# The norms of 512 rows without TensorE's three products into an unused bank: a decoder on eight Trainium2 cores

## The chip, the cores and the metric

The kernel runs on the 8 cores of one Trainium2 chip, cores 0 to 3 on one die and 4 to 7 on the other. Two sequences of 512 tokens are worked on; four cores compute the same sequence, each with its own copy, and each hands back one quarter of it. The cores don't talk to each other. A core has TensorE (PE, matmuls; PEld is its weight load), VectorE (DVE), ScalarE (ACT), GpSimd (POOL) and SyncE (SP, which issues the transfers). The metric is the time on the device of the slowest core, in microseconds.

## The reference

A decoder of four layers in float32, on x of (2, 512, 128), each sublayer behind a norm:

```python
x = x + L0_attn(_layernorm(x))          # causal, 16 heads of 8
x = x + L0_xattn(_layernorm(x), ctx)    # 77 context rows
x = x + L0_ffn(_layernorm(x))           # 8 experts, best 6, and a shared one
x = x + L1_attn(_layernorm(x))          # relative bias, best 32 scores
x = x + L1_xattn(_layernorm(x), ctx)
x = x + L1_ffn(_layernorm(x))           # 8 experts, best 2
x = x + L2_attn(_layernorm(x))          # gated recurrence
x = x + L2_xattn(_layernorm(x), ctx)    # inside: 2 layers, each 3 rmsnorms, rotary, 16 heads of 64; a last rmsnorm
x = x + L2_ffn(_layernorm(x))           # ternary weights
x = x + L3_attn(_layernorm(x))          # state space
x = x + L3_xattn(_layernorm(x), ctx)
x = x + L3_ffn(_layernorm(x))

def _layernorm(x, axis=-1, eps=1e-05):
    m = jnp.mean(x, axis=axis, keepdims=True)
    v = jnp.var(x, axis=axis, keepdims=True)
    return (x - m) / jnp.sqrt(v + eps)
```

## The kernel before

A core holds its sequence as four tiles of 128 tokens x 128 channels in on-chip memory (`x_sb`). The program is a chain of blocks, and at the end of a block every engine waits for the others. A norm is one block (`normalise`), and so is each piece of the stage behind it (projections, attention, experts). The order within a block is written out by hand with semaphores.

A norm of 512 rows (`tiles` = 4) goes so. VectorE makes the statistics of the four tiles: with the mean taken off by L159 to L164, for an rmsnorm by L169 to L173. GpSimd raises them to the power -1/2 (L195). VectorE scales the rows (L136 or L138), with GpSimd taking the last tile of a norm that takes the mean off, ScalarE two tiles of an rmsnorm (L228). TensorE transposes each tile as its rows come (L218), into banks 0 and 1; ScalarE (L233) and VectorE (L187, L189) copy the halves out to `xn_t`, which the next block multiplies. Before it waits for rows, TensorE multiplies a constant 128x512 tile by the identity into bank 7, `WARM` = 3 times (L213). Nothing reads the outcome. A float32 product of 512 columns stands in the records as two MATMULs; a transpose stands as one.

15 norms do this, numbered here in the order in which they run. Norms 1 to 8 are at 6.7, 118.1, 138.4, 173.5, 467.1, 519.7, 593.8 and 607.2 us on core 0; they take the mean off. Norms 9 to 15 are the rmsnorms at 613.9, 770.1, 840.6, 856.7, 1013.7, 1083.6 and 1101.3 us. Norm 8 is followed by norm 9 with nothing between them. Behind norm 1 stands the causal attention, behind 2 a context attention, behind 3 the experts of layer 0, behind 4 the attention with the best scores, behind 5 a context attention, behind 6 the experts of layer 1, behind 7 the recurrence. Behind 9 and 12 stand rotary projections and self attention, behind 10 and 13 rotary projections and context attention, behind 11 and 14 a feed-forward, behind 15 a last projection. Two later norms of 512 rows have other matmuls in the products' place (`beside`), and the last two norms have one tile; these four have no such products.

Of the kernel before, what the change touches and what calls it, by code (L numbers as in the profile page):

```python
# [24 lines left out]
TB = T // P  # L25
# [6 lines left out]
ROUND = 12582912.0  # L32
WHOLE = 1.5 * 2.0 ** 34
BARS = (-(2.0 ** 111), -(2.0 ** 100), 2.0 ** 80)
WARM = 3


class Signal:
# [21 lines left out]
class Chain:  # L60
# [6 lines left out]
    def link(self, eng, ins):  # L67

        self.count += 1
        ins.then_inc(self.sem, 1)  # L70
        eng.wait_ge(self.sem, self.count)
# [50 lines left out]
def normalise(core, src, ident, mean_free=True, weight=None, keep_rows=None, loads=(), tiles=TB, prefetch=None,  # L122
              also_pool=None, beside=None):

    nc, sig = core.nc, core.sig

    others = [] if tiles == 1 else [tiles - 1] if mean_free else [1, 3]  # L130
    by_dve = [t for t in range(tiles) if t not in others]

    def scale_row(eng, t):

        if mean_free:
            return eng.tensor_scalar(core.xn[:, t, :], src[:, t, :], core.mv[:, t, 0:1], core.rstd[:, t:t + 1],  # L136
                                     ALU.subtract, ALU.mult)
        return eng.tensor_scalar(core.xn[:, t, :], src[:, t, :], core.rstd[:, t:t + 1], None, ALU.mult)  # L138

    def wait_rows(eng, n):  # L140

        eng.wait_ge(sig["norm_rows"].sem, sig["norm_rows"].at(sum(t < n for t in by_dve)))
        if any(t < n for t in others):
            eng.wait_ge(sig["act_done"].sem, sig["act_done"].at(sum(t < n for t in others)))

    with nc.Block() as block:
        if prefetch is not None:
            @block.sync
            def _(sp):
                prefetch(sp)  # L150

        @block.vector
        def _(dve):
            link = core.dve_chain.link
            for s, v in loads:
                dve.wait_ge(s, v)
            if mean_free:
                for t in range(tiles):
                    last = nc.vector.bn_stats(core.stats[:, t, :], src[:, t, :])  # L159
                link(dve, last)  # L160
                for t in range(tiles):
                    last = nc.vector.bn_aggr(core.mv[:, t, :], core.stats[:, t, :])
                link(dve, last)
                nc.vector.tensor_scalar(core.spread[:, :tiles], core.mv[:, :tiles, 1], 1e-5, None, ALU.add).then_inc(  # L164
                    sig["norm_stats"].sem, sig["norm_stats"].step())
            else:

                for t in range(tiles):
                    last = nc.vector.tensor_tensor_reduce(  # L169
                        out=core.xn[:, t, :], in0=src[:, t, :], in1=src[:, t, :], scale=1.0 / C, scalar=0.0,  # L170
                        op0=ALU.mult, op1=ALU.add, accum_out=core.spread[:, t:t + 1])
                link(dve, last)
                nc.vector.tensor_scalar(core.spread[:, :tiles], core.spread[:, :tiles], 1e-16, None, ALU.max).then_inc(  # L173
                    sig["norm_stats"].sem, sig["norm_stats"].step())

            dve.wait_ge(sig["norm_scale"].sem, sig["norm_scale"].at(1))
            for t in by_dve:
                scale_row(nc.vector, t).then_inc(sig["norm_rows"].sem, sig["norm_rows"].step())
            if keep_rows is not None:
                wait_rows(dve, tiles)  # L180
                nc.vector.tensor_copy(keep_rows[:], core.xn[:])
            if tiles > 1:

                dve.wait_ge(sig["norm_turned"].sem, sig["norm_turned"].at(2))
                half, turned = core.xn_t[:, tiles * P // 2:tiles * P], core.bank[1][:, :tiles * P // 2]
                if weight is None:
                    nc.vector.tensor_copy(half, turned)  # L187
                else:
                    nc.vector.tensor_scalar(half, turned, weight, None, ALU.mult)  # L189

        @block.gpsimd
        def _(pool):

            pool.wait_ge(sig["norm_stats"].sem, sig["norm_stats"].at(1))
            nc.gpsimd.tensor_tensor(core.rstd[:, :tiles], core.spread[:, :tiles], core.minus_half[:, :tiles],  # L195
                                    ALU.pow).then_inc(sig["norm_scale"].sem, sig["norm_scale"].step())
            if mean_free and others:

                pool.wait_ge(sig["norm_scale"].sem, sig["norm_scale"].at(1))
                for t in others:  # L200
                    scale_row(nc.gpsimd, t).then_inc(sig["act_done"].sem, sig["act_done"].step())
            if also_pool is not None:
                also_pool(pool)

        @block.tensor
        def _(pe):
            for sem, value in loads:
                pe.wait_ge(sem, value)
            if beside is not None:
                beside[0](pe)  # L210
            for _ in range(WARM if tiles == TB and beside is None else 0):

                nc.tensor.matmul(core.bank[7][:], ident, core.warm, start=True, stop=True)  # L213
            for t in range(tiles):
                wait_rows(pe, t + 1)
                half = 2 * t // tiles if tiles > 1 else 0
                at = t * P - half * tiles * P // 2
                ins = nc.tensor.transpose(core.bank[half][:, at:at + P], core.xn[:, t, :], ident)  # L218
                if t == tiles - 1 or 2 * (t + 1) == tiles:
                    ins.then_inc(sig["norm_turned"].sem, sig["norm_turned"].step())  # L220

        @block.scalar
        def _(act):
            if not mean_free and others:

                act.wait_ge(sig["norm_scale"].sem, sig["norm_scale"].at(1))
                for t in others:
                    nc.scalar.activation(core.xn[:, t, :], src[:, t, :], ACT.Copy, scale=core.rstd[:, t:t + 1]).then_inc(  # L228
                        sig["act_done"].sem, sig["act_done"].step())

            act.wait_ge(sig["norm_turned"].sem, sig["norm_turned"].at(1))
            n = tiles * P // (2 if tiles > 1 else 1)
            nc.scalar.activation(core.xn_t[:, :n], core.bank[0][:, :n], ACT.Copy if weight is None  # L233
                                 else ACT.Identity, scale=1.0 if weight is None else weight)
            if beside is not None:
                beside[1](act)
    core.end_region()
# [2685 lines left out]
```

## Time and profile before

| | us |
|---|---|
| median of 2 runs | 1211.55 (1209.09 to 1214.01) |
| profiled execution | 1212.83 |
| its span, slowest core (core 0) | 1211.0 |
| spans of the other cores | 1194.1 to 1200.3 |

The span runs from the first to the last instruction of a core. A profile gives each engine's instructions with start and duration, and the clock that TensorE was granted: 1.00 is the full 2.4 GHz, 0.50 the half of it, 1.2 GHz. "Idle before, releaser" behind an instruction is how long its engine had nothing to do and what ended that. PEq is TensorE's own sequencer, such as a block's end.

### The profile page before, as it was taken

How to read it: one execution, taken by the hardware profiler on the slowest of the kernel's cores; microseconds unless marked ns; L12 is line 12 of the kernel's file. 1: busy time of each engine (PE TensorE's matmuls, PEld its weight loads, DVE VectorE, ACT ScalarE, POOL GpSimd, SP SyncE). 2: the span in 40 equal slices, each digit the busy share in tenths (PEclk: the TensorE clock that was granted, in tenths of full speed). 3: DMA queues.
4: the chain of work that ended last, by engine and by line, in shares of the span. 5: the costliest groups of instructions: out<-in, count | busy, mean ns of one | idle time of the engine just before them, and what ended most of it. 6: DMA issues, size and time to landing. Idle time of an engine off the chain costs nothing. (4 is left out here: it accounts for less than half of the span.)

```text
span 1211.0 us, 15596 instructions; the slowest of 8 cores (1194.1 to 1211.0 us)
## 1 busy us (share of the span) xinstructions
PE 1011.0 (83%) x4903; PEld 551.7 (46%) x4927; DVE 720.8 (60%) x1848; ACT 630.2 (52%) x1330; POOL 472.2 (39%) x446
## 2 busy tenths in 40 slices
PE   6998588888888857989798999879989998797456
PEld 2554342344444434646533444455434444555334
DVE  4564466899999933821367444483574543843645
ACT  4675124788888851433225777334357773331221
POOL 5111104788888812500055444341454343510001
PEclk9587796799999957889989999989989998898565
DMA  3300803000000001400010000020300000011000
GB/s 93 107 1 2 242 1 139 0 1 1 1 1 1 1 1 49 178 1 1 1 52 1 1 1 1 1 70 1 122 1 1 1 1 1 1 63 77 0 1 2
DMA packets 8290, 36.91 MB, mean 30 GB/s; under 512 B 913, under 2 KB 1425, under 8 KB 6802
## 3 DMA queue, kind: packets, MB, share of 16 engines
q1 hardware_dynamic: 8210, 35.93, 8.9%
q8 instruction: 40, 0.66, 0.2%
q14 instruction: 40, 0.33, 0.1%
HBM read 35.86 MB, written 0.07 MB: 30 GB/s over the span
## 5 line engine op out<-in xcount | busy, mean ns | idle before, releaser
L195 POOL TENSOR_TENSOR rstd<-spread,minus_half 128x4 f32<-128x4 f32 (+1 forms) x19 | 18.5, 973 | 339.1 <-DVE spread L164 246.2
L1074 DVE CUSTOM_DVE_ANT_0 w_e<-bank,key_add 128x512 f32<-128x512 f32 x128 | 87.7, 687 | 105.3 <-PE bank L1016 99.7
L1064 POOL TENSOR_SCALAR w_e<-w_e,xn 128x512 f32<-128x512 f32 x128 | 88.3, 695 | 132.5 <-DVE xn L1082 132.5
L878 POOL TENSOR_SCALAR t_first<-t_s,t_best 128x512 bf16<-128x512 f32 x64 | 100.0, 1563 | 54.1 <-PE bank L720 21.3
L1118 ACT ACTIVATE w_et<-bank 128x512 f32<-128x512 f32 x128 | 76.1, 597 | 47.2 <-PE bank L1016 46.4
L887 POOL TENSOR_SCALAR t_second<-t_s,t_best 128x512 bf16<-128x512 f32 x64 | 100.1, 1565 | 0.0
L1108 ACT ACTIVATE w_e<-w_e,xn 128x512 f32<-128x512 f32 x128 | 91.8, 717 | 3.6 <-DVE xn L1074 3.6
L1016 PEld LDWEIGHTS bank<-const_sb,w_e 128*128 128x128 f32 x512 | 54.3, 140 | 71.2 <-issue 38.9
L213 PE MATMUL bank<-const_sb 128*128 128x512 f32 x90 | 60.2, 823 | 28.8 <-PEq L1161 7.5
L317 POOL TENSOR_TENSOR rope_part<-rope_raw,arena 128x512 f32<-128x512 f32 (+1 forms) x64 | 75.3, 1201 | 21.2 <-ACT rope_raw L302 17.3
L702 PE MATMUL bank<-arena,const_sb 128*128 128x512 f32 x128 | 75.5, 675 | 8.5 <-POOL t_second L887 4.0
L1007 PE MATMUL bank<-arena 64*128 64x512 f32 x256 | 75.6, 675 | 5.2 <-DVE xn L1074 3.1
L1016 PE MATMUL bank<-const_sb,w_e 128*128 128x128 f32 x512 | 76.3, 282 | 0.7 <-ACT w_et L1118 0.7
L1028 PE MATMUL bank<-w_et,v 128*64 128x512 f32 x256 | 67.7, 615 | 4.9 <-ACT w_et L1118 4.9
L233 ACT ACTIVATE xn_t<-bank 128x256 f32<-128x256 f32 (+1 forms) x12 | 4.4, 366 | 113.5 <-PE bank L218 113.5
L302 ACT ACTIVATE rope_raw<-bank 128x512 f32<-128x512 f32 (+1 forms) x64 | 32.4, 507 | 43.8 <-PE bank L283 25.6
L340 DVE TENSOR_TENSOR arena<-rope_part,rope_swapped 128x512 f32<-128x512 f32 x48 | 54.9, 1182 | 0.1
L1720 PE MATMUL bank<-xn_t,arena 128*128 128x512 f32 (+1 forms) x98 | 51.0, 646 | 4.0 <-ACT hid L1787 2.3
L730 PE MATMUL bank<-const_sb,t_s 128*128 128x128 f32 x256 | 42.8, 295 | 11.6 <-ACT t_low L923 8.0
L1735 PEld LDWEIGHTS bank<-arena,hid 128*128 128x128 f32 (+1 forms) x392 | 46.6, 192 | 12.4 <-issue 5.7
L907 ACT ACTIVATE t_s<-bank 128x512 f32<-128x512 f32 x64 | 37.7, 589 | 27.8 <-PE bank L708 27.8
L1735 PE MATMUL bank<-arena,hid 128*128 128x128 f32 (+1 forms) x392 | 48.8, 278 | 3.2 <-DVE hid L1834 1.8
(392 smaller groups left out, 2300.0 us busy)
## 6 DMA issues: line engine op xcount, KB each, us to landing
arena<-in_ffn SPq DMA_DIRECT2D x8, 1024.0 KB, 9.4
arena<-in_relative SPq DMA_DIRECT2D x16, 448.0 KB, 13.0
arena<-in_cross SPq DMA_DIRECT2D x8, 896.0 KB, 10.7
arena<-in_self SPq DMA_DIRECT2D x8, 512.0 KB, 6.9
small_sb<-in_early SPq DMA_DIRECT2D x1, 1945.5 KB, 14.0
arena<-in_ffn SPq DMA_DIRECT2D x4, 409.0 KB, 5.7
small_sb<-in_late SPq DMA_DIRECT2D x1, 1504.5 KB, 6.4
arena<-in_first SPq DMA_DIRECT2D x1, 1030.0 KB, 9.1
```

Source lines behind the costliest of these rows:

```text
L317: nc.gpsimd.tensor_tensor(rope[3][:, n % RAW, :nd], rope[2][:, n % RAW, :nd], rope[0][plain[i][5]][:, :nd], ALU.mult).then_inc(sig["cos_do ...
L702: nc.tensor.matmul(s_bank[u % NS][:], flip, bias(4 * g + j, qt), start=True, stop=False)
L878: nc.gpsimd.tensor_scalar(first_mask[:, u % 2, :], s_sb[:, u % NW, :], best[:, u % NL, 7:8], None, ALU.is_ge).then_inc(sig["first_masked"] ...
L887: nc.gpsimd.tensor_scalar(second_mask[:, u % 2, :], s_sb[:, u % NW, :], best[:, u % NL, 15:16], None, ALU.is_ge).then_inc(sig["second_mask ...
L1007: nc.tensor.matmul(s_bank[(u + h) % NS][:], q[rows(h), p, qt * P:(qt + 1) * P], k[rows(h), p, :], start=True, stop=True).then_inc(sig["s_d ...
L1016: ins = nc.tensor.transpose(t_bank[u % NT2][:, c * P:(c + 1) * P], e_sb[:, u % NE, c * P:(c + 1) * P], ident)
L1028: ins = nc.tensor.matmul(o_bank[rows(h), :], v[:, c, at:at + 64], e_t[:, (2 * p + h) % NTS, c, :], start=c == 0, stop=c == TB - 1)
L1064: nc.gpsimd.tensor_scalar(e, e, rden[:, u:u + 1], 1.0, ALU.mult, ALU.mult).then_inc(sig["norm_rows"].sem, sig["norm_rows"].step())
L1074: nc.vector.tensor_tensor_reduce(out=e_sb[:, u % NE, :], in0=s_bank[u % NS][:], in1=key_add, scale=-scale, scalar=3.0e38, op0=ALU.add, op1 ...
L1108: nc.scalar.activation(e, e, ACT.Exp, bias=least[:, u:u + 1], scale=-1.0, accum_out=den[:, u:u + 1]).then_inc(sig["exp_done"].sem, sig["ex ...
L1118: nc.scalar.activation(e_t[:, (2 * p + h) % NTS, :, qt * P:(qt + 1) * P], t_bank[u % NT2][:].rearrange("p (k q) -> p k q", q=P), ACT.Copy) ...
L1735: ins = nc.tensor.matmul(out, hid[:m, r % 2, c, t * P:(t + 1) * P], down(c), start=c == 0, stop=c == nch - 1 and row is None)
```

## The change

The loop with the three products goes, and its constant. The waits ahead of it, the transposes behind it and everything else stay.

```diff
@@ -32,7 +32,6 @@
 BARS = (-(2.0 ** 111), -(2.0 ** 100), 2.0 ** 80)
-WARM = 3
@@ -208,9 +207,6 @@
             if beside is not None:
                 beside[0](pe)
-            for _ in range(WARM if tiles == TB and beside is None else 0):
-
-                nc.tensor.matmul(core.bank[7][:], ident, core.warm, start=True, stop=True)
             for t in range(tiles):
                 wait_rows(pe, t + 1)
```

## Rows read from the trace of the kernel before

**Rows 1.** The profile's page: span, busy time by engine, 40 slices in tenths.
```profile
span 1211.0 us, 15596 instructions; the slowest of 8 cores (1194.1 to 1211.0 us)
PE 1011.0 (83%) x4903; PEld 551.7 (46%) x4927; DVE 720.8 (60%) x1848; ACT 630.2 (52%) x1330; POOL 472.2 (39%) x446
PEclk9587796799999957889989999989989998898565
```

**Rows 2.** The list of cores: span and mean granted clock.
```profile
core 0: 1211.0 us, clock 0.874
core 2: 1195.4 us, clock 0.893
```

**Rows 3.** Windows, cores 0, 2, 2, 7: length, busy by engine (count), PEclk, DMA, GB/s.
```profile
519.72:593.77 74.05, 69.29 (x358) 46.10 (x359) 15.98 (x60) 27.88 (x39) 1.89 (x2) 0.95 0.00 1
...
508.11:580.56 72.45, 67.78 (x358) 45.39 (x359) 15.99 (x59) 27.88 (x39) 1.90 (x2) 0.98 0.00 1
...
1084.88:1093.85 8.97, 6.81 (x26) 3.94 (x26) 2.76 (x13) 1.17 (x3) 1.01 (x1) 0.97 0.00 0
...
1087.85:1097.74 9.89, 7.73 (x26) 4.55 (x26) 2.76 (x13) 1.17 (x3) 1.01 (x1) 0.83 0.00 0
```

**Rows 4.** Timeline of norm 11 on core 0: start, length, engine, line, operation.
```profile
840.90 2.81 PE L213 MATMUL bank<-const_sb 128*128 128x512 f32 x6 [1.04 <-PEq L1298]
...
843.55 0.79 PE L218 MATMUL bank<-const_sb,xn 128*128 128x128 f32 x4
...
845.16 0.67 PE L1720 MATMUL bank<-xn_t,arena 128*128 128x512 f32 x1 [0.82 <-PEq L146]
```

**Rows 5.** Timeline of norm 14 on core 0.
```profile
1083.87 4.51 PE L213 MATMUL bank<-const_sb 128*128 128x512 f32 x6 [1.04 <-PEq L1298]
...
1086.17 0.70 ACT L228 ACTIVATE xn<-y_sb,rstd 128x128 f32<-128x128 f32 x2 [5.79 <-POOL rstd L195]
...
1088.22 0.60 PE L218 MATMUL bank<-const_sb,xn 128*128 128x128 f32 x4
```

**Rows 6.** Timeline of norm 3 on core 0.
```profile
138.50 4.69 PE L213 MATMUL bank<-const_sb 128*128 128x512 f32 x6 [7.46 <-PEq L1161]
...
141.04 1.01 DVE L136 TENSOR_SCALAR xn<-x_sb,mv,rstd 128x128 f32<-128x128 f32 x3 [1.12 <-POOL rstd L195]
...
143.03 0.60 PE L218 MATMUL bank<-const_sb,xn 128*128 128x128 f32 x4
```

**Rows 7.** Windows of norms 13 and 15 on core 0, columns as in rows 3.
```profile
1013.65:1019.40 5.75, 5.44 (x7) 2.26 (x8) 1.59 (x11) 0.69 (x2) 1.03 (x1) 0.50 0.00 0
...
1101.60:1104.90 3.30, 3.30 (x4) 1.48 (x5) 1.59 (x11) 0.69 (x2) 1.01 (x1) 0.51 0.00 0
```

**Rows 8.** Instructions of L213 and L218: count, duration ns min/median/max, first and last.
```profile
L213 PE MATMUL bank<-const_sb x90: 592/680/1194, 6.7 to 1105.4; 128*128 128x512 f32 x90
...
L218 PE MATMUL bank<-const_sb,xn x70: 272/273/477, 12.0 to 1201.0; 128*128 128x128 f32 x70
```

**Rows 9.** Timeline of TensorE, core 0: first and last of nine low norms' products.
```profile
6.74 5.46 PE L213 MATMUL bank<-const_sb 128*128 128x512 f32 x6 [6.74 <-DMA const_sb<-in_constants]
...
1101.60 4.43 PE L213 MATMUL bank<-const_sb 128*128 128x512 f32 x6 [1.12 <-PEq L1709]
```

**Rows 10.** Timeline of core 1: first matmuls of the stage behind norm 1.
```profile
13.86 1.52 PE L402 MATMUL bank<-xn_t,arena 128*128 128x512 f32 x3 [1.30 <-PEq L146]
```

**Rows 11.** Windows on core 0 where TensorE idles within a stage and comes back.
```profile
1035.70:1040.00 4.30, 0.04 (x1) 0.00 (x0) 4.30 (x7) 0.00 (x0) 2.54 (x3) 1.00 0.01 2
1040.00:1041.40 1.40, 0.00 (x0) 0.01 (x1) 1.10 (x2) 0.00 (x0) 0.02 (x1) 0.50 0.00 0
1041.40:1046.80 5.40, 5.38 (x20) 5.22 (x21) 2.62 (x7) 0.72 (x1) 1.78 (x1) 0.50 0.00 0
```

**Rows 12.** Waits from 617 to 628 us on core 0: total us, times, longest.
```profile
DVE rope_swapped L330 <- PE bank L277: 3.2, 1, 3.2
```

**Rows 13.** Window on core 0 in the stage behind norm 1, columns as in rows 3.
```profile
28.00:70.60 42.60, 42.60 (x161) 22.21 (x160) 23.93 (x74) 26.84 (x86) 6.43 (x15) 0.50 0.31 87
```

## The prediction

> **What bounds the kernel now.** I read the page's head and slices first: TensorE is busy 83% of a span of 1211.0 us, no other engine over 60%, and its granted clock moves all through the run between full and half [rows 1]. The list of cores says the same of all eight: core 2 took 1195.4 us at 0.893, and core 0, the slowest, 1211.0 us at 0.874 [rows 2]. The windows price the clock. The stage from the sixth norm to the seventh took 74.05 us on core 0 at 0.95 and 72.45 us on core 2 at 0.98 [rows 3]. 5% and 2% below full over some 73 us are 3.7 and 1.4 us of lost clock, that is 7.2 and 3.3 us at half speed (the columns are rounded), so some 3.9 us more at half speed cost 1.6 us: close to half of the time spent low. In this kernel time is TensorE's work divided by its clock, plus stretches in which TensorE waits for a norm.
>
> Then the timeline of three norms, because the change lies in them. In a norm at full clock (840.9) the six records of the three products last 2.81 us and the transposes start at 843.55, as soon as the rows come [rows 4]. Here the products cost nothing. In a norm that begins at half clock (1083.9) they last 4.51 us; the rows are ready at 1086.87, but the transposes start at 1088.22 [rows 5]. The same at 138.5, where the norm takes the mean off: the last row is there at 142.05, the products run on to 143.19 [rows 6]. So the products are free in a norm at full clock, and hold the transposes up in one at half clock. But they buy something: TensorE's low time then runs beside VectorE's statistics, and the clock is full again when the next stage's matmuls start (0.50 up to 1019.4, full behind it) [rows 7].
>
> **The change, part by part.** It takes away 15 x 3 products (90 records) [rows 8]; nothing is added, moved or reordered, and no wait, transfer or bank changes its order. Bank 7 is read by nobody in a norm. TensorE's queue holds the loads' waits, then the rows' waits, as before.
>
> *Gain.* 9 of the 15 norms begin low on core 0. Their products last 5.46, 4.67, 4.69, 4.24, 5.46, 4.45, 5.46, 4.51 and 4.43 us, together 43.4 [rows 5, 6, 9], against 9 x 2.81 = 25.3 at full clock: 18.1 us too long. Not all of it is on the path. With the mean taken off (5 of them), the last row comes later: at 142.05 plus one transpose at its longest (477 ns) [rows 8] the block would end near 142.55 where it ends at 143.63, a gain of 1.1 of 1.88 us; over the five I take off 0.9 each. In the four others (1086.87 + 0.48 against 1088.82, a gain of 1.5 of 1.70) 0.2 each. Left are 18.1 - 4.5 - 0.8 = 12.8 us. Behind the first norm the stage's first matmul also needs weights that are still on their way: on core 1, where the norm was shorter, it still waits 1.30 us behind the transposes [rows 10]. Half of the first norm's gain goes into that wait; I take off another 0.9: **12 us gained**. Bounds: 10 to 14.
>
> *Loss.* Without the products TensorE is idle from the last stage's end to the first row. At 840 that is from 839.86 to 843.55, about 3.7 us; with the mean taken off some 4.6. What idling does, the rows within stages show: TensorE did nothing from 1035.7 on, and after 4.3 us of that its clock was low [rows 11]. So nearly every norm will now hand a low clock to the next stage, the six that are full today too. How long it stays low, the same rows tell: matmuls came back at 1041.4, and the clock rose at 1046.8, 5.4 us later. From a norm's first product to the rise it was 3.3 us at 1101.6 and some 5.5 at 1013.96 [rows 7]. Less than the mean of the three, since a slice of each low time will pass before the stage's first product: I take 4.2 us of the stage's own matmuls at half clock, which cost 2.1 us where TensorE sets the pace.
>
> Does it, at the start of a stage? 14 norms have a stage behind them (the eighth is followed by another norm). In the rotary projections it does: VectorE waits 3.2 us for its first bank [rows 12] and then works without a break, so what its start is late, the stage ends late. The projections, experts and feed-forwards behind norms 1, 3, 4, 6, 9 to 14, and the last projection behind 15, start in this way: 11 x 2.1 = 23.1 us. The recurrence (norm 7) starts with four products in a chain: 1.7. The two small context attentions are shorter and looser: 1.5 behind norm 5 and 0.7 behind norm 2. **27 us lost.** Bounds: a low stretch inside the final projection cost core 7 only 0.92 us (9.89 us against core 2's 8.97) [rows 3], 14 x 0.9 = 13; with 5.5 us low each, 14 x 2.75 = 38. The value is nearer the upper end, because the low times that the rows show are of 3.3 to 5.5 us.
>
> A rule bears on how long a stage stays low. The rows show transposes as single records of 273 ns, products as pairs [rows 8]. The Trainium skill (TensorE: Matmul & The Clock Gate, Part 4: PE-mode transpose) says that a transpose in TensorE's own mode does not count as busy for the clock in the way a matmul does. By that the low time counts from the stage's first product, as in my sum, and 27 us are lost; if the four transposes counted, the 1.6 us from the first of them to the first product (843.55 to 845.16) would come off each low time, 14 x 0.8 = 11 us less, 16 lost and 1217 us in all. No row of the kernel before tells the two apart.
>
> *Sum.* Profiled execution: 1212.83 us (span 1211.0 and 1.8 around it), within 0.1% of the median of 1211.55. 1212.8 - 12 + 27 = **1228 us**, 1.3% slower. A core like core 2, with six low norms, gains less (some 7) and loses as much: 1195.4 + 1.8 + 20 = 1217. Core 0 is slowest today by its clock's luck, mostly in stretches that no norm touches; some core will have such luck again, and I leave the sum at core 0's.
>
> **Rivals.**
> - *The starts are partly hidden.* Weight and function loads, GpSimd's zeroing and small matmuls that a slow clock hardly stretches cover part of each restart, as in core 7's 0.92 us. Then 13 us are lost: 1212.8 - 12 + 13 = 1214, no change. For it: behind norms 10 and 13 a stage starts with products of 77 columns instead of 512. Against it: VectorE's 3.2 us of waiting for TensorE. The Trainium skill (TensorE: Matmul & The Clock Gate, Part 1: The HAM clock gate) puts the whole ramp penalty under 1% of a typical kernel's span, which is 12 us here; by that the time would be 1213. What the rows at 1041.4 show speaks against it, as fourteen restarts would have to fit into that. Chance 0.14.
> - *The low clock holds on (slower by over 2%).* A stage entered low does not rise at the first chance: in half-loaded stages the clock stays low, as it does now from 28 to 71 us on core 0, all matmuls at half clock though TensorE is never idle there [rows 13]. The price is half of each extra low us; it crosses 2% where a restart costs 2.7 us instead of 2.1, at 5.4 us low. With 6 us, 14 x 3 = 42 lost: 1243. For it: the 5.4 us at 1041.4, and the 43 us. Against: the rise after 3.3 us. Chance 0.27.
> - *The other side: the clock survives the norm.* If the statistics' gap is too short to bring it down, only the gain is left: 1212.8 - 12 = 1201, 0.9% faster. It decides from the point where fewer than 12 / 2.1, six of fourteen stages, start low. Against: every row of idling. Chance 0.05.
> - *Forecast*, between 1215 and 1236: 0.52.
>
> **How the numbers follow.** About 2% is what a measurement of this kernel can tell from no change: below 1187 or above 1236. No case gives 1187; 0.02 is for what no case holds. Above 1236 are the low clock that holds on (0.27) and 0.03 of the forecast: 0.30. The rest, 0.14 + 0.05 + 0.49 = 0.68, is within 2%. The range leaves out the surviving clock and the far end of the third case: 1211 to 1244. The likeliest case's own is 1215 to 1236.
>
> **What would show it.** (a) Six full-clock norms: transposes at the same distance from the statistics, but at 0.50 clock, and the stages behind longer by some 2 us (16.1 to 18 at 840). (b) Low norms: transposes as soon as rows are there, the norm 1 to 2 us shorter, the stage behind longer by more; the eighth, with no stage of its own, only shorter. (c) Mean clocks of all cores lower, at 0.84 to 0.87: each of nine low norms stays low some 4 us longer, each of six full ones turns low for about 6. (d) VectorE, ScalarE and GpSimd unchanged in busy time; TensorE's busy time down by less than the products' 60 us, since other matmuls are longer. Wrong it is if stages start at full clock after 4 us of idling, or if a stage that starts low ends no later.

## The result, and the profile after

The changed kernel takes 1234.18 us (median of 11 runs, 1224.08 to 1236.91), the kernel before 1211.38 (median of 10) beside it: a ratio of 1.0193, with an interval of 1.0154 to 1.0231. It is slower, by 23 us where 15 had been forecast (1212.8 to 1228); the interval leaves open whether by more than 2%. This ratio and those below are taken from fast runs alone, without a slower state of the chip that shows in a few executions of any kernel (1282 us in one of the ten above). The page of its profiled execution (1235.07 us, core 4 the slowest) and the list of cores answer to [rows 1, 2]:

```profile
span 1232.8 us, 15447 instructions; the slowest of 8 cores (1218.8 to 1232.8 us)
PE 994.5 (81%) x4837; PEld 546.5 (44%) x4837; DVE 717.5 (58%) x1848; ACT 630.2 (51%) x1330; POOL 468.6 (38%) x446
PEclk9587586699999956889879999789899997887565
```

```profile
core 0: 1223.0 us, clock 0.852
...
core 2: 1230.3 us, clock 0.843
...
core 4: 1232.8 us, clock 0.841
...
die 0 (median of its cores): 1222.5 us, clock 0.853
die 1 (median of its cores): 1223.3 us, clock 0.852
```

ScalarE works exactly as long as before, VectorE and GpSimd 3 us less. Between the two slowest cores TensorE's busy time falls by 16.5 us only, though the products alone took 60 us: the rest was given back as other matmuls at half clock. The mean clock of each of the eight cores is lower than any of theirs before. A core spent 243 to 304 us at half clock before and spends 352 to 393 now. The die medians rose from 1196.9 (both) by some 26 us.

The timeline of norm 11 on core 4 after the change answers to [rows 4]:

```profile
858.49 0.69 ACT L224 ACTIVATE xn<-y_sb,rstd 128x128 f32<-128x128 f32 x2 [5.79 <-POOL rstd L194]
858.49 0.48 DVE L137 TENSOR_SCALAR xn<-y_sb,rstd 128x128 f32<-128x128 f32 x2 [1.12 <-POOL rstd L194]
858.83 1.11 PE L214 MATMUL bank<-const_sb,xn 128*128 128x128 f32 x4 [3.69 <-DVE xn L137]
860.77 1.19 PE L1716 MATMUL bank<-xn_t,arena 128*128 128x512 f32 x1 [0.82 <-PEq L145]
```

TensorE is idle for 3.69 us, the four transposes last 1.11 us instead of 0.79, and the stage's first product 1.19 instead of 0.67. That is the half clock, at a place where it was full. The clock rises at 863.9, 3.1 us after that product. Windows of the same stage, and then some whole stages, each from the start of its norm to the start of the next (length, TensorE, weight load, VectorE, ScalarE, GpSimd, granted clock, transfers):

```profile
859.00:860.00 1.00, 0.95 (x4) 0.54 (x4) 0.02 (x1) 0.62 (x2) 0.00 (x0) 0.50 0.00 0
860.00:862.90 2.90, 2.13 (x3) 1.13 (x4) 0.47 (x1) 1.36 (x3) 0.00 (x0) 0.50 0.00 0
862.90:873.76 10.86, 9.36 (x46) 5.87 (x45) 0.68 (x1) 2.70 (x4) 0.00 (x0) 0.95 0.00 0
855.87:873.76 17.89, 12.61 (x52) 7.71 (x52) 2.76 (x13) 5.20 (x8) 1.01 (x1) 0.81 0.00 0
530.77:605.72 74.95, 66.75 (x352) 46.06 (x352) 15.99 (x59) 27.88 (x39) 1.90 (x2) 0.93 0.00 1
1102.22:1121.41 19.19, 13.93 (x54) 8.56 (x54) 7.05 (x24) 5.20 (x8) 1.01 (x1) 0.73 0.55 219
1121.41:1133.16 11.75, 6.94 (x20) 4.71 (x20) 2.76 (x14) 1.17 (x3) 1.01 (x1) 0.58 0.00 1
1126.30:1133.10 6.80, 5.83 (x16) 3.98 (x16) 0.69 (x1) 0.00 (x0) 0.00 (x0) 0.50 0.01 2
```

The fourth line is the whole stretch from norm 11 to norm 12. The last but one is that of norm 15 and the last projection. Its clock is at half from the first product to the end and comes back only in the norm behind it, and it takes 11.75 us where core 2 had needed 8.97 [rows 3]. How the wait of the rotary projections behind norm 9 grew from the 3.2 us of [rows 12], the waits of core 0 after the change show (total us, times, longest):

```profile
DVE rope_swapped L326 <- PE bank L273: 5.0, 1, 5.0
```

Cut at GpSimd's power instruction of each norm, the run gives a table by stage; each entry is the median of the eight cores. A stage here is the rest of its norm and what stands behind it, so gain and loss of one norm stand in one row. The last column is worked out from the prediction's terms, for a core with six low norms: what its stage loses less what its norm gains.

| from norm | before | after | change | forecast, typical core |
|---|---|---|---|---|
| 1 | 103.8 | 105.9 | +2.1 | +1.2 |
| 2 | 20.0 | 21.0 | +1.0 | +0.7 |
| 3 | 35.0 | 37.9 | +2.9 | +1.1 |
| 4 | 290.6 | 292.2 | +1.6 | +2.1 |
| 5 | 52.9 | 56.4 | +3.5 | +1.0 |
| 6 | 72.3 | 75.3 | +3.0 | +2.1 |
| 7 | 13.4 | 15.2 | +1.8 | +1.7 |
| 8 | 6.1 | 4.9 | -1.2 | -1.3 |
| 9 | 155.1 | 158.5 | +3.4 | +2.1 |
| 10 | 70.5 | 70.9 | +0.4 | +0.7 |
| 11 | 16.1 | 17.9 | +1.8 | +2.1 |
| 12 | 156.6 | 158.0 | +1.4 | +2.1 |
| 13 | 70.1 | 70.4 | +0.3 | 0 |
| 14 | 16.3 | 19.2 | +2.9 | +2.1 |
| 15 | 9.0 | 11.8 | +2.8 | +2.1 |

The changes sum to some 28 us (medians of stages don't add up exactly to the 26 of the dies). After the change the clock is at half at TensorE's first instruction behind each of the 15 norms on each of the 8 cores; before, it was full there in all 120 cases.

### The profile page after: what moved, and what is told of

It reads as the page before. It is cut to its first block and busy times, and to the rows that moved or that the text cites. A ratio compares the mean times of both kernels' runs of the same rounds, so it can differ in the third digit from the quotient of the medians.

```text
span 1232.8 us, 15447 instructions; the slowest of 8 cores (1218.8 to 1232.8 us)
## 1 busy us (share of the span) xinstructions
PE 994.5 (81%) x4837; PEld 546.5 (44%) x4837; DVE 717.5 (58%) x1848; ACT 630.2 (51%) x1330; POOL 468.6 (38%) x446
## 5 line engine op out<-in xcount | busy, mean ns | idle before, releaser
L214 PE MATMUL bank<-const_sb,xn 128*128 128x128 f32 x70 | 20.0, 422 | 77.6 <-DVE xn L135 51.5
L1003 PE MATMUL bank<-arena 64*128 64x512 f32 x256 | 73.1, 653 | 6.1 <-DVE xn L1070 4.0
L1716 PE MATMUL bank<-xn_t,arena 128*128 128x512 f32 (+1 forms) x98 | 54.5, 685 | 4.5 <-ACT hid L1783 2.8
L279 PE MATMUL bank<-xn_t,arena 128*128 128x512 f32 x96 | 52.4, 673 | 1.7 <-PEq L145 1.7
L799 DVE MAX8 t_best<-t_s 128x8 f32<-128x512 f32 x64 | 43.7, 682 | 15.2 <-ACT t_s L903 14.8
## 6 DMA issues: line engine op xcount, KB each, us to landing
arena<-in_cross SPq DMA_DIRECT2D x8, 896.0 KB, 10.1
```

What stands on the lines that cost most here:

```text
L1003: nc.tensor.matmul(s_bank[(u + h) % NS][:], q[rows(h), p, qt * P:(qt + 1) * P], k[rows(h), p, :], start=True, stop=True).then_inc(sig["s_d ...
L1716: ins = nc.tensor.matmul(core.bank[n % 2][:m, :], w(c), x, start=True, stop=True)
```

## Experiments

The theory: in a norm TensorE's clock falls while TensorE is idle, the products keep it or bring it back, and each stage pays for what it starts low. Rivals: the products work through something else (TensorE merely being busy, its queue, bank 7); transposes would not do the same; and the price is not made at the restarts. Unless said otherwise, each edit is against the kernel before.

**e1_thin: the same instructions with one row.**

```diff
-                nc.tensor.matmul(core.bank[7][:], ident, core.warm, start=True, stop=True)
+                nc.tensor.matmul(core.bank[7][:], ident[0:1, :], core.warm[0:1, :], start=True, stop=True)
```

> The kernel before with its 45 products kept, but from one row instead of 128: same instructions, same 512 columns, same place in the queue, hardly any of the array at work (what they leave in bank 7 is as unused as before). If the loss comes from TensorE's clock (my theory), what these thin products do depends on whether the chip takes them for work: if not, the norms end low and the stages behind norms 9, 14 and 15 take the changed kernel's 158.5, 19.2 and 11.8 us (median core) instead of 155.1, 16.3 and 9.0, and on top the products at half clock hold the transposes up, some 1.5 us in each of 15 norms: 1212 + 22 + 15 = 1245 us or more, mean clocks near 0.85. If the chip goes by busy time alone, all is as before: 1212 us. Rival (the products help by something else than the clock, such as keeping TensorE's queue or its reads of memory going): 1212 us while the clock in the norms is low.

Measured: ratio 1.040 (1.0344 to 1.0456), median 1266.5 us. Three products of 512 columns stand at the same place in the queue, write the same bank, and use one of the array's 128 rows. The form of L213 on core 6:

```profile
L213 PE MATMUL bank<-const_sb x90: 587/1054/1188, 6.2 to 1147.2; 1*128 1x512 f32 x90
```

The window of norm 11 and its stage on core 0 (columns as in [rows 3]), and the timeline of norm 12, which follows it:

```profile
860.32:880.66 20.34, 17.70 (x58) 9.38 (x58) 2.76 (x13) 5.20 (x8) 1.01 (x1) 0.75 0.00 1
```

```profile
880.98 4.16 PE L213 MATMUL bank<-const_sb 1*128 1x512 f32 x6 [1.04 <-PEq L1709]
885.06 1.11 PE L218 MATMUL bank<-const_sb,xn 128*128 128x128 f32 x4
887.00 1.19 PE L283 MATMUL bank<-xn_t,arena 128*128 128x512 f32 x1 [0.82 <-PEq L146]
```

The median of a record is 1054 ns where it was 680 [rows 8]. TensorE is at least as busy in the norms as in the kernel before, and yet the clock is at half at the first product behind each norm on each core. Norm 11's stage takes 20.3 us, longer than with no products at all (17.9), because the slow products also hold the transposes up. The other stages say the same (medians of the cores: norm 14 20.4, norm 15 13.65, norm 9 161.0). The expectation for a clock that falls, 1245 us or more, holds. So the effect doesn't come from the queue, the bank or busy time alone; it comes with the clock.

**e2_turns: transposes in the products' place, as long as they.**

```diff
-WARM = 3
+WARM = 24
...
-                nc.tensor.matmul(core.bank[7][:], ident, core.warm, start=True, stop=True)
+                nc.tensor.transpose(core.bank[7][:, :P], core.warm[:, :P], ident)
```

> The kernel before with 24 transposes of a constant 128x128 tile in the place of each norm's three products, about as long at full clock (24 x 0.12 = 2.8 us). If transposes don't count for the clock (the rule weighed in the prediction), the norms end low as in the changed kernel, stages behind norms 14 and 15 take 19.2 and 11.8 us or longer, and the time is 1234 us or more. If they count as much as products do, 1212 us, with 16.3 and 9.0 us. In between if they count in part.

Measured: median 1218.5 us of 6 runs beside 1214.75 for the kernel before. On most cores of the profiled execution long stretches stand at a granted clock of 0.81, whatever the stage, so no ratio is taken from it and core 3 is read, which has no such stretch (core 2 has none either). It spans 1192.5 us at 0.898, as the quickest core before (1194.1 at 0.898); core 2's 1209.0 us come from the stages of norms 1 and 4 (113.1 and 293.7 us), like core 0's 1211.0 before. Timelines of core 3's norm 14 and, last, of norm 10 on core 0, which began low:

```profile
1068.41 2.81 PE L213 MATMUL bank<-const_sb 128*128 128x128 f32 x24 [1.04 <-PEq L1298]
...
757.72 5.36 PE L213 MATMUL bank<-const_sb 128*128 128x128 f32 x24 [1.05 <-PEq L997]
```

Windows of the stages of norms 14 and 15 on core 3:

```profile
1068.09:1084.41 16.32, 13.67 (x78) 9.92 (x78) 7.05 (x23) 5.20 (x8) 1.01 (x1) 1.00 0.66 258
1084.41:1093.38 8.97, 6.81 (x44) 5.49 (x44) 2.76 (x13) 1.17 (x3) 1.01 (x1) 0.97 0.00 0
```

24 transposes last 2.81 us at full clock, to the hundredth what the products did [rows 4], and the clock stays full: 16.32 and 8.97 us, against 19.19 and 11.75 without them, and 155.1 against 158.5 behind norm 9. On core 0 the clock rises at 763.8, 6.1 us after the transposes' start in a low norm and before the stage's first product. Behind all 15 norms on all 8 cores it is full when the stage begins, as with products, where it is at half in all 120 cases without them. So these transposes keep the clock up and bring it back as the products do. The Trainium skill (TensorE: Matmul & The Clock Gate, Part 4: PE-mode transpose) has it the other way, and the measurement decides.

**e3_two: two products instead of three.**

```diff
-WARM = 3
+WARM = 2
```

> Two products per norm instead of three (1.9 us at full clock, 3.6 at half). My theory: TensorE is idle some 1 us longer in a norm at full clock, which today's stretches of 2.6 us and more say is not always survived; in a norm at half clock the transposes are held up 1.8 us less each, but the rise comes no sooner. With the clock mostly kept: 1212 - 6 = 1206 us. With the clock lost in most norms: 1225 to 1235 us. Rival (each product is worth a third of the 22 us): 1219 us.

Measured: ratio 1.003 (1.0002 to 1.0058). That is 4 us more than the kernel before, where 6 less, 7 more or 13 to 23 more were expected: a mixture. Two cores without a stretch at 0.81 take it apart. The windows of core 2, then of core 3, around norm 10:

```profile
757.22:761.30 4.08, 3.77 (x7) 1.72 (x8) 1.59 (x11) 0.69 (x2) 1.02 (x1) 0.58 0.00 0
761.30:770.00 8.70, 7.88 (x39) 5.04 (x38) 6.89 (x21) 4.43 (x13) 6.58 (x11) 1.00 0.00 0
757.22:825.20 67.98, 57.69 (x292) 38.33 (x292) 46.03 (x102) 26.56 (x52) 28.62 (x27) 0.92 0.09 32
...
769.00:777.80 8.80, 7.98 (x32) 6.57 (x31) 4.11 (x18) 2.37 (x9) 3.74 (x9) 0.50 0.00 0
765.02:837.45 72.43, 62.71 (x292) 42.36 (x292) 44.73 (x102) 26.77 (x52) 27.71 (x27) 0.84 0.08 30
```

On core 2 the clock was full again before the norm ended, and the stage took 67.98 us. On core 3 it missed that, stayed at half until 777.8, 12.8 us after the norm's start and right through the stage's 77-column matmuls, and the stage took 72.43. The same program, 4.45 us apart. Not all of it is the start's: core 3's clock fell once more within the stage, for 3.4 us from 815.3, and core 2's did not.

**e4_no_eighth: no products in norm 8 alone**, which has no stage behind it.

```diff
-            for _ in range(WARM if tiles == TB and beside is None else 0):
+            for _ in range(WARM if tiles == TB and beside is None and keep_rows is None else 0):
```

> The kernel before without the products of norm 8 alone, which has no stage behind it but norm 9 (with its own three products). Theory: norm 8 takes 4.9 us instead of 6.1 (median core), as in the changed kernel, and nothing is lost: norm 9's products still lift the clock before its stage, so that stage stays at 155.1 us or gains little; span 1.2 us shorter on every core. Rival: norm 9 starts from a colder state and its stage grows by 1.5 us or more, as norm 9's three products alone no longer lift the clock in time.

Measured: 1214.94 us in one run (before 1214.75). The timeline of core 0 through norms 8 and 9:

```profile
597.15 1.27 PE L218 MATMUL bank<-const_sb,xn 128*128 128x128 f32 x4 [4.16 <-DVE xn L136]
599.18 4.61 PE L213 MATMUL bank<-const_sb 128*128 128x512 f32 x6 [0.77 <-PEq L146]
603.62 0.60 PE L218 MATMUL bank<-const_sb,xn 128*128 128x128 f32 x4
```

Norm 8 is 4.86 us long instead of 6.1, as said. But norm 9 now begins low and its products last 4.61 us, so that its transposes come late: norm 9's stage takes 156.7 us on this core instead of 155.1. The gain of 1.25 us is given back as 1.6. On the eight cores the stage takes 156.7 to 159.0 us, 158.4 in the median; on some the clock falls again later in the stage, and all have a stretch at 0.81 in it, so the median can't be put down to the norm alone. The theory's "nothing is lost" fell: even a norm without a stage behind it hands its clock on. Of the rival the size holds (1.5 us or more), not the reason, as the clock is full again before the stage's first product on all eight cores.

**e6_only_14_15: the changed kernel, with products put back in norms 14 and 15 alone** (edit against the changed kernel).

```diff
-              also_pool=None, beside=None):
+              also_pool=None, beside=None, warm=0):
...
+            for _ in range(warm):
+
+                nc.tensor.matmul(core.bank[7][:], ident, core.warm, start=True, stop=True)
...
-                normalise(core, core.y_sb, ident, mean_free=False, weight=w["norm_w"][:, 4 + l:5 + l],
+                normalise(core, core.y_sb, ident, mean_free=False, weight=w["norm_w"][:, 4 + l:5 + l], warm=3 * l,
...
-            normalise(core, core.y_sb, ident, mean_free=False, weight=w["norm_w"][:, 6:7])
+            normalise(core, core.y_sb, ident, mean_free=False, weight=w["norm_w"][:, 6:7], warm=3)
```

> The changed kernel with the three products put back in norms 14 and 15 alone. Theory (each norm's products pay in the stage behind it, by the clock): the stage behind 15 returns from 11.8 to 9.0 us, as norm 15 then begins at full clock; the one behind 14 from 19.2 to 16.3 us, or to 17.7 if norm 14 begins low and its products hold the transposes up. All stages ahead of norm 14 stay as in the changed kernel: medians of the dies near 1218 instead of 1223. Rival (the loss belongs to the whole run, such as a chip kept cooler or slower by less work): nothing local, stages behind 14 and 15 remain near 19 and 12 us.

Measured: 1236.23 us in one run. The stages ahead of norm 14 are within 0.8 us of the changed kernel's in the median (17.85 behind 11, 158.0 behind 12), but for norm 4's, 294.1 instead of 292.2. Windows of the stages of 14 and 15 on core 0, then on core 4:

```profile
1098.62:1114.84 16.22, 13.57 (x60) 8.37 (x60) 7.05 (x23) 5.20 (x8) 1.01 (x1) 1.00 0.79 260
1114.84:1125.04 10.20, 8.04 (x26) 4.76 (x26) 2.76 (x13) 1.17 (x3) 1.01 (x1) 0.80 0.00 0
...
1094.94:1112.67 17.73, 15.08 (x60) 8.92 (x60) 7.04 (x23) 5.20 (x8) 1.01 (x1) 0.90 0.60 238
1112.66:1122.52 9.86, 7.70 (x26) 4.52 (x26) 2.76 (x14) 1.17 (x3) 1.01 (x1) 0.84 0.00 0
```

19.2 became 16.2 on two cores and some 17.7 on the others, 11.75 became 9.8 to 10.2. The price is made where the norm stands, and three products in that norm win most of it back; the rest, up to the 9.0 of before, is missing because the clock fell once more within the last stage. The dies' medians, 1227.1 and 1219.6 us, are not the 1218 that were expected. One execution can't show 3 us of 1236, so only the stages are read.

**e5, e7 and e8: what beats both kernels.** If a missed rise costs up to 4.5 us, idling within stages should be filled too. e5 is the kernel before with two products instead of three in norms 10 and 13, whose stages start with short matmuls:

```diff
-              also_pool=None, beside=None):
+              also_pool=None, beside=None, warm=WARM):
...
-            for _ in range(WARM if tiles == TB and beside is None else 0):
+            for _ in range(warm if tiles == TB and beside is None else 0):
...
-                normalise(core, core.y_sb, ident, mean_free=False, weight=w["norm_w"][:, 2 + l:3 + l],
+                normalise(core, core.y_sb, ident, mean_free=False, weight=w["norm_w"][:, 2 + l:3 + l], warm=2,
```

> The kernel before with two products instead of three in norms 10 and 13 alone, the two that always begin at half clock and end late. With two products everywhere the stages behind them took 68.0 us each where three give 70.5 and 70.1 and none 70.9 and 70.4. Theory: that gain is local, 2.3 us each, and the other stages stay as before: spans 4 to 5 us shorter, 1212 - 4.5 = 1207 us against the kernel before at 1212. Rival (it came from how the low times fell in that kernel's stages before them): 70 us again, and no change.

Measured: 1210.24 us, ratio 0.9968 (0.9931 to 1.0005), no sure change. Both stages have a median of 68.0 us (from 70.5 and 70.1), but core 3 missed both rises and took 72.4 twice. That "the other stages stay as before" fell too: those of norms 11, 14 and 15 are 0.7 to 0.8 us longer in the median, since norms 11 and 14 now begin low on four cores each and norm 15's stage is low for longer, and norm 5's, ahead of the edit, is 2.3 us longer.

e7 is e5 with products into a free bank at three places where TensorE idles within a stage: at the end of the cross projections ahead of a context attention, behind a context attention's last product, and ahead of the recurrence's transposes.

```diff
+def fill(core, n, bank):
+
+    for _ in range(n):
+        core.nc.tensor.matmul(bank[:], core.ident, core.warm, start=True, stop=True)
...
+            if spread is not None and rope is not None:
+                wait_taken(pe, i - NB)
+                fill(core, 5, core.bank[i % NB])
...
+            fill(core, 5, core.bank[7])
...
+            fill(core, 4, core.bank[7])
```

> The kernel of two products in norms 10 and 13, and more idle stretches filled with the same products: 5 behind the context attention's last product (idle 7.5 us before norm 3), 4 before the recurrence's transposes (idle 4.4 us), 5 at the end of the two cross projections (idle 5.7 us each). Theory: what costs is a restart at half clock, 1 to 3 us each; kept up, norm 3 begins at full clock (stage 34 us, not 35.0), norms 7 and 8 take 12.9 and 4.9 us instead of 13.4 and 6.1, and the stages behind 10 and 13 lose another 2 us each: some 7 us below the kernel of two products, 1200 us, 1% under the kernel before. Rival (filled stretches run over at half clock and hold the next work up, as the products do in low norms): gain eaten, 1207 us or more.

Measured: 1204.68 us (12 runs) beside 1212.77 (23 runs), ratio 0.9940 (0.9911 to 0.9969). It is 0.6% faster than the kernel before: the interval lies below 1. How much of it the fills give and how much the two products, this run alone doesn't tell. On core 2, the timeline shows the third fill (four products, eight records), and the window the stretch from norm 7 to norm 9, with the recurrence in it. The last fence is the same stretch of the kernel before, also on core 2:

```profile
588.50 3.60 PE L125 MATMUL bank<-const_sb 128*128 128x512 f32 x8
```

```profile
581.79:599.37 17.58, 13.82 (x36) 5.68 (x36) 10.13 (x32) 3.65 (x6) 3.80 (x4) 1.00 0.12 44
```

```profile
580.56:599.89 19.33, 12.42 (x28) 5.29 (x28) 10.12 (x32) 3.65 (x6) 3.79 (x4) 0.82 0.22 80
```

TensorE does 1.4 us more, at a clock of 1.00 instead of 0.82, and the stretch is 1.75 us shorter. Not all came as expected: norm 10 missed its rise on 6 of 8 cores (13 us low, 72.7 us), and norm 3's stage stayed at 34.9 us. Norms 7 and 8 took 12.95 and 4.6 us, where 12.9 and 4.9 had been said.

e8 is e7 with three products again in norms 10 and 13 (without `warm=2`), to catch those rises.

> The kernel with the filled idle stretches, and three products again in norms 10 and 13. With two, the profile showed the stages behind them at 67 us on cores where the clock rose within the norm, and at 70 to 73 us on cores where it missed that rise and then stayed low for 13 us. Theory: a third product makes the rise certain at some 0.9 us of delay: stages of 68 to 69 us on all cores, without a stretch of 13 us, together 3 us below the kernel with two, so 1202 us or less, and the cores closer together. Rival (the long low stretch comes from the stage's own small matmuls whatever the norm does): 72 us on most cores again, 1205 us.

Measured: 1207.03 us, ratio 0.9962 (0.9937 to 0.9988): the low stretches of 13 us are gone, but norm 10's stage takes 69.5 and norm 13's 70.3 us, where the kernel before has 70.5 and 70.1. The low norm itself and falls of the clock later in the stage, to half and to 0.81, eat what was won. As e8 has the fills and three products everywhere, its interval shows what the fills alone are worth: some 0.4%. Whether e7 or e8 is faster is not shown, as their intervals overlap.

## Why the forecast was right in direction and short in size

*What bounds the kernel*: held. The other engines' work is all but unchanged, and the time moved with TensorE's clock. e1 shows it from the other side, products that keep TensorE busy at a lower clock.

*(a) Six full-clock norms*: shown, but for one detail. Norm 11 starts its stage at 0.50 and takes 17.9 us where 18 had been said [rows 4]. The transposes start at the same distance from the statistics, as said (1.39 us behind the start of the power instruction before, 1.38 after, and at most 0.1 later in the other such norms). But at half clock the last of them ends 0.3 us later, 2.49 us behind it instead of 2.18 (2.82 instead of 2.57 with the mean taken off). The reading that the products cost nothing in such a norm stands, but taking them away costs something inside the norm too.

*(b) Low norms*: shown in kind. Norm 8 became 1.2 us shorter (1 to 2 said), and 1.25 in e4. The other low norms can't be read apart from their stages, so the 12 us of the gain as a whole are not shown.

*The loss, the term that was mis-sized*: "4.2 us of the stage's own matmuls at half clock, which cost 2.1 us". From the stage's first product to the rise the median core took 4.8, 7.6, 3.8, 8.6, 10.1, 3.1, 3.7, 9.1, 3.1, 5.6, 8.0, 5.9 and 10.7 us behind norms 1, 3 to 7 and 9 to 15, 6.5 in the mean. Behind norm 2 the clock did not rise before norm 3's stage, and behind norm 15 not before the next norm. The three values behind the 4.2 us came from norms and from a stretch with dense matmuls. The stages that start with matmuls of 512 columns and all rows (1, 4, 7, 9, 11, 12, 14) had the clock back after 3.1 to 5.9 us, those that start otherwise after 7.6 to 10.7. The routing behind norm 6 on core 4:

```profile
535.94 0.57 PE L1643 MATMUL bank<-small_sb,xn_t 128*128 128x8 f32 x2 [0.77 <-PEq L145]
536.44 0.59 PE L1645 MATMUL bank<-rows_sb 1*128 1x8 f32 x2
540.10 1.22 PE L1716 MATMUL bank<-xn_t,arena 128*128 128x512 f32 x1
```

Matmuls of 8 columns, half of them with one row, go on at half clock, and the first large one is still low 4 us later. In the last projection every second matmul is a one-row bias, and all of it runs at half clock. That one-row matmuls left the clock low e1 shows. For the short ones the cause is argued only: no run changed the width alone, and the same matmuls had both outcomes. Behind norm 5 the clock was back after 3.7 to 4.5 us on three cores and after 8.5 or 8.6 on the five others, and the feed-forwards behind 11 and 14, which begin alike, took 3.1 and 5.9 us. In kind this is the rival "the low clock holds on", at a part of the stages.

The price of a low us was sized somewhat high in turn, and it depends on the place. The norm 1 stages of cores 4 and 0 after the change run the same program:

```profile
8.12:121.04 112.92, 100.94 (x476) 52.88 (x476) 63.99 (x189) 70.32 (x213) 28.12 (x49) 0.75 0.13 40
8.27:115.33 107.06, 95.09 (x476) 49.67 (x476) 63.63 (x189) 70.10 (x213) 28.26 (x49) 0.82 0.13 41
```

Core 4 is at half clock for 55.9 us and core 0 for 37.5, and 18.4 us more cost 5.9, or 0.32 us each. In norm 4's stage it is 20.3 us more for 6.1, or 0.30. At the start of a short stage with large matmuls it is nearer to the 0.5 of the prediction: norm 11's stage is 1.7 us longer, 0.3 of it from the transposes, for 3.1 us low at its start, and norm 14's 2.9 for 5.9, so some 0.45 in both.

And the first low stretch is not the whole loss. Behind norm 9 the clock is back after 3.7 us, but on all eight cores it falls once more some 30 us later, for 3.4 us, and the stage is 3.4 us longer where 2.1 had been forecast. In the kernel before only cores 0, 6 and 7 had that second fall, and their stages took 156.2 to 156.9 us instead of 155.1. The prediction had no term for later falls.

By stage, the change was 0.7 to 2.5 us above the forecast behind norms 1, 3, 5, 6, 9, 14 and 15, and 0.3 to 0.7 below behind 4, 10, 11 and 12. The table's 28 us and the 7 us that a typical core gains by the prediction's own estimate make some 35 us lost, 2.5 us for each of fourteen restarts where 1.9 was forecast. That is 8 us, about the shortfall (6 us in the dies' medians, 7 in the slowest core). The rival on the low clock put the crossing of 2% at 2.7 us a restart; its own sum, 1212.8 - 12 and fourteen restarts up to 1236, gives 2.5, and the measured 1.9% lies next to it.

*The rule on transposes*: I weighed it and summed by it, and e2 shows that it doesn't hold here. By my own fork, transposes that count should have made the low times shorter and the time 1217. The time was above 1228, so the low times grew for the other reason, and the two errors point opposite ways. That the sum fell near the measurement is partly luck, as these errors and the price of a low us offset each other.

*The slowest core*: the sum was left at core 0 because "some core will have such luck again". That held. Core 0 itself rose by 12 us only, 1211.0 to 1223.0, since its stages of norms 1 and 4 were 5.7 us shorter this time; the die medians rose by 26 and the slowest core's span by 22. Where the luck sits is clearer now: core 4's 1232.8 come from two stages, norm 1's (112.9 us against core 0's 107.1) and norm 4's (298.3 against 292.3). Together they are 11.8 us, more than the 9.8 that part the two spans.

*(c), (d)*: held in the main. Clocks are 0.841 to 0.856, within the 0.84 to 0.87 said. A typical core's half-clock time grew by some 100 us, where (c)'s own figures add up to 78 for one with six low norms. TensorE's busy time fell by less than the products', as said; VectorE and GpSimd lost 3 us where no change was said.

*Rivals*: "starts are partly hidden" (1214) is excluded by the interval; that part of a low stretch is covered is real, as prices of 0.3 to 0.45 above show. "The clock survives the norm" fell in every norm. The prediction weighed beside the first rival a rule on the ramp (the Trainium skill, TensorE: Matmul & The Clock Gate, Part 1: The HAM clock gate), a penalty of under 1% of a typical kernel's span. This kernel lies above it: the change alone costs 1.9%, with the low norms' gain already taken off.

What stays open: why the clock falls for longer in stages 1 and 4 on some cores that run the same program, and whether e7's fills in norm 10's stage can be placed so that no core misses the rise.

## What to carry to other kernels

Where TensorE sets the pace and waits some 4 us in a chain of short blocks, full-width matmuls (or transposes) into a bank nobody reads are worth their place: they cost nothing at full clock, and each start they keep full saves some 2.5 us here. Price such a product by the clock of the work behind it, not by its own time: 60 us of products whose outcome nobody reads were worth 23 us of the whole. And cost a restart from traces of the stage that stands there, since stages that begin with one-row, 8-column or 77-column matmuls were low for 8 to 11 us here, and those with 512-column ones for 3 to 6. Read the stages further on, too: in e4 and e5 some of them got longer by as much as the edited norm had won.

## What the runs showed beside this

- One-row products of 512 columns left the clock at half at the end of every norm, though TensorE was as busy (e1); 24 transposes of 128 columns had it at full there, as three full products had (e2).
- With the products gone the cores run in step: stages 11, 14 and 15 take 17.85 to 17.90, 19.17 to 19.19 and 11.75 us on all eight, where before they differed with each core's clock.
- A third level of the granted clock, 0.81, stands in stretches in the profiles of all the experiments, at the same times on both cores of a pair (0 and 1, 2 and 3, and so on) and not for a whole run. The stages of norms 11, 14 and 15, which e1, e2 and e6 are read from, are free of it. A window of e1, core 6:

```profile
903.10:930.00 26.90, 26.39 (x51) 10.86 (x49) 25.93 (x33) 9.56 (x16) 18.23 (x13) 0.81 0.00 0
```

Neither the profile of the kernel before nor that of the changed one has it.
